# Up-projection of a conditional block in 32x32 diagonal tiles, with weights per block and responses moved to the end

## The chip, the cores and the metric

The kernel runs on one core of one Trainium2 chip. The time is the device time of one execution in microseconds, the median of the runs shown. Five engines work beside each other, each in its own program order, and meet only through semaphores: PE (TensorE: matmuls; its weight loads are listed as PEld), DVE (VectorE), ACT (ScalarE), POOL (GpSimd) and SP, which here only starts DMAs.

## What is computed

The input `x` has 128 batches of 32 tokens of 128 values. Each batch passes through four blocks:

```
rotate:   pairs of values are turned by theta[b] and phi[b]
layer 1:  h = gelu(x @ Wi[e1[b]] + bi);  x1 = LN(x + h @ Wo[e1[b]] + bo) * gamma + beta     (8 experts, 128 -> 512 -> 128)
layer 2:  a = gelu(x1 @ down_W.T + down_b)                                                  (128 -> 32)
          c = a @ expert_W[e2[b]].T + expert_b + domain_emb                                 (16 domains, 32 -> 32)
          x2 = LN(x1 + c @ up_W.T + up_b) * ln_gamma + ln_beta                              (32 -> 128)
layer 3:  gate[b] = a number per batch from the mean of x2 over its tokens and a safety score
          out = x2 + gate[b] * (x2 @ M + row),  M from U, V (made orthonormal column by column) and resp_w
```

## The kernel before

**Front.** From the expert ids the kernel works out slots that put the batches of one layer-1 expert side by side, four batches to a window. The windows number W = 38. An indirect DMA of POOL (`gather`, L266) fetches the rows of x in slot order, four windows to a block; ACT (`turn_a`) and DVE (`turn_b`, L611) rotate them and PE transposes them (`x_turn`, L826). `wo`, the second weights of all eight experts (2048 KB), is fetched whole at the start; `wi` is fetched window by window by SP into four buffers.

**Window loop.** For each window w PE does `turn(w - 4)` (a transpose of a finished window, L865), `to_hidden(w)` (four matmuls with `wi`, L838) and `to_tokens(w - 1)` (a transpose of x, a bias and four matmuls with `wo`, L851 to L856). ACT does the gelu (L431). DVE and POOL do the layer norm: statistics L642 and L649 and result `y1` (L658) on DVE, the power -0.5 (L291) on POOL. Beside it runs one step per window of the orthonormalisation of U and V, a chain in which each link waits for the one before: a shuffle of DVE (L646), a power of POOL (L279), three small operations and an update of DVE (L662 to L670), then the next shuffle. POOL does its gathers (L266) in the same order list.

**Drain.** When the windows are done, the 128 batches, now in order of their numbers, pass through layers 2 and 3 in NQ = 8 groups of 16 batches (512 tokens, four column blocks g of 128). For group i, with its function in the code:

- PE `down` (L956, result for 4 row blocks of 32, side by side), ACT `hidden` (gelu, L466), PE `expert` (bias L970 and 16 matmuls of 32x32 on the diagonal blocks of the array, L975).
- ACT `spread` (L460): four copies, one per row block, put the domain products into `eobd`, a tensor that is zero off its diagonal blocks. PE `up`: four transposes of `x1T` into a bank (L985), then four full matmuls of `eobd` with the up weights (L989). The two groups in flight have two banks, `UP`.
- DVE statistics (L741, L745, L753, L754), POOL power and product (L315, L318), ACT `normalize` (L475) out of the bank into `y2`. The bank is free for group i + 2 after that.
- PE `back` (four transposes, L999), ACT `x2_T` (L485), DVE `pool_sum` (L716), PE `gate` (L1009), ACT `gate_h1` (L445), PE `strength` (L1029), ACT `gate_tanh` (L452), DVE `strengths` (L723). `gate(i)` waits for the tanh of group i - 1.
- POOL scales and shifts `y2` into `x2k` (L326, L328). PE `response` (L1020 and four matmuls, L1023), DVE `finish` (L734) into one of two buffers `oS`, POOL starts the store (L333).

Each engine goes through these in a loop over t that is written out by hand; the order inside one t and the offset of each function set which group it works on. This order, not a planner, decides what waits behind what.

## Time and profile before

| | us |
|---|---|
| median of 3 runs | 166.0 (165.58 to 166.88) |
| the profiled execution | 165.54 |
| its span, first to last instruction | 163.7 |

| engine | busy us (share of the span) |
|---|---|
| PE | 143.2 (87%) |
| PE weight loads | 131.5 (80%) |
| DVE | 110.9 (68%) |
| ACT | 108.0 (66%) |
| POOL | 107.6 (66%) |

The front lasts until 18.77, the window loop until 110.50 (the first L956 row of the drain), the drain until the end. The shares are means over these three, which have different limits. In a timeline row the first number is the start, the second the time until the last of the merged instructions ends; a matmul row's end is modelled, and the next instruction starts before it. How long an instruction keeps its engine is therefore read from the start of the next row. Matmuls of f32 take two passes, so four matmuls show as x8. The granted clock shows 1.00 for 2.4 GHz and 0.50 for 1.2 GHz; in the first microseconds it shows 1.00 although matmuls there last twice as long as later.

### The profile page before, as it was taken

The numbers are of one execution on the slowest core, as the hardware profiler recorded it, in microseconds if no ns is written. First come the engines' busy times: TensorE is split into PE (matmuls) and PEld (weight loads), VectorE is DVE, ScalarE is ACT, GpSimd is POOL, SyncE is SP. The second block draws the span as 40 slices with busy tenths as digits, with TensorE's granted clock in tenths as the row PEclk, the third lists the DMA queues.
The fourth block names the chain that finished last, engine by engine and source line by source line (L and its number), as shares of the span: only waits on it lengthen the run. The fifth ranks groups of instructions, "written<-read, shape, count | busy, mean of one in ns | idle before, by whom it ended". The sixth has DMA issues, their size and how long they took to land.

```text
span 163.7 us, 4769 instructions
## 1 busy us (share of the span) xinstructions
PE 143.2 (87%) x1433; PEld 131.5 (80%) x1433; DVE 110.9 (68%) x523; ACT 108.0 (66%) x333; POOL 107.6 (66%) x208
## 2 busy tenths in 40 slices
PE   6769699999999999999999999998879999755800
PEld 2458599999999999999999999885668998655700
DVE  0658757778887878878788878422547987472820
ACT  3043646948878787968878768456799997855400
POOL 5154127877878787887877753231289998999952
PEclk9999999999999999999999999999999999987965
DMA  4999425582956955453544331000000021011131
GB/s 86 389 381 356 158 83 173 166 288 72 289 165 150 227 153 181 130 175 100 179 128 132 99 115 58 5 0 4 4 0 4 2 70 64 6 64 64 64 128 64
DMA packets 12970, 20.37 MB, mean 124 GB/s; under 512 B 5849, under 2 KB 6290, under 8 KB 12818
## 3 DMA queue, kind: packets, MB, share of 16 engines
q1 hardware_dynamic: 10892, 14.30, 28.0%
q0 software_dynamic: 1584, 5.24, 9.0%
q10 hardware_dynamic: 470, 0.53, 1.2%
q8 instruction: 12, 0.20, 0.5%
q14 instruction: 12, 0.10, 0.2%
HBM read 17.16 MB, written 2.65 MB: 121 GB/s over the span
## 4 chain that ended last, share of the span: by engine, by line
PE 68%; POOL 14%; ACT 4%; issue 4%; DVE 4%; DMA 3%; POOLq 1%; ACTq 0%; DVEq 0%
PE bank L838 22%; PE bank L856 22%; POOL x2k L328 4%; POOL out L333 4%; PE bank L865 3%; DMA xg<-in_x,gi 3%; PE bank L826 3%; POOL x2k L326 3%; PE bank L851 3%; POOL ln2s L315 3%; PE bank L989 2%; PE bank L776 2%; ACT y L475 1%; PE bank L853 1%; ACT eobd L460 1%
## 5 line engine op out<-in xcount | busy, mean ns | idle before, releaser
L431 ACT ACTIVATE hT<-bank,vecW 128x128 f32<-128x128 f32 x152 | 43.5, 370 | 2.6 <-PE bank L838 2.1
L838 PE MATMUL bank<-xT,wi 128*128 128x128 f32 x304 | 42.2, 284 | 0.8 <-ACT xT L380 0.8
L856 PE MATMUL bank<-wo,hT 128*128 x304 | 42.3, 282 | 0.0
L838 PEld LDWEIGHTS bank<-xT,wi 128*128 128x128 f32 x304 | 38.8, 200 | 1.1 <-issue 1.1
L856 PEld LDWEIGHTS bank<-wo,hT 128*128 128x128 f32 x304 | 37.1, 192 | 0.5
L279 POOL TENSOR_TENSOR gsv<-Zp,phalf 64x1 f32<-64x1 f32 x32 | 22.9, 715 | 19.3 <-DVE Zp L646 19.1
L414 ACT ACTIVATE x1T<-bank,vecW 128x128 f32 x38 | 17.5, 460 | 13.9 <-PE bank L865 13.9
L291 POOL TENSOR_TENSOR rstd<-ve,mhalf 128x1 f32<-128x1 f32 x38 | 20.9, 551 | 3.2
L611 DVE SCALAR_TENSOR_TENSOR xr<-xg,tr,xr 128x128 f32<-128x128 f32 x40 | 16.5, 425 | 0.7 <-ACT xr L374 0.7
L642 DVE BATCH_NORM_STATS2 bst<-bank 128x6 f32<-128x128 f32 x38 | 10.9, 287 | 7.6 <-PE bank L856 7.5
L658 DVE TENSOR_SCALAR y<-bank,mv,rstd 128x128 f32<-128x128 f32 x38 | 15.1, 397 | 0.6 <-POOL rstd L291 0.6
L475 ACT ACTIVATE y<-bank,ln2s 128x128 f32<-128x128 f32 x32 | 12.0, 459 | 4.5 <-POOL ln2s L318 4.5
L288 POOL TENSOR_SCALAR ve<-mv 128x1 f32<-128x1 f32 x38 | 7.3, 192 | 10.4 <-DVE mv L649 10.4
L266 POOL DMA_INDIRECT xg<-in_x,gi x10 | 10.1, 1014 | 4.1 <-issue 1.6
L315 POOL TENSOR_TENSOR ln2s<-ln2s,mhalf 128x4 f32<-128x4 f32 x8 | 8.2, 1028 | 6.6 <-DVE ln2s L753 6.5
L741 DVE BATCH_NORM_STATS2 bst<-bank 128x6 f32<-128x128 f32 x32 | 7.1, 286 | 7.6 <-PE bank L989 7.4
L865 PE MATMUL bank<-cst,y 128*128 128x128 f32 x38 | 11.4, 299 | 0.1
L380 ACT ACTIVATE xT<-bank 128x512 f32<-128x512 f32 x10 | 6.0, 597 | 7.9 <-PE bank L826 7.9
L662 DVE TENSOR_SCALAR gsv<-gsv 64x1 f32<-64x1 f32 x32 | 4.7, 146 | 9.2 <-POOL gsv L279 6.3
L328 POOL TENSOR_TENSOR x2k<-x2k,lnr 128x512 f32<-128x512 f32 x8 | 10.1, 1266 | 0.6
L851 PE MATMUL bank<-cst,xT 128*128 128x128 f32 x38 | 10.5, 276 | 0.0
L999 PE MATMUL bank<-cst,y 128*128 128x128 f32 x32 | 5.4, 293 | 5.4 <-ACT y L475 5.4
(209 smaller groups left out, 288.5 us busy)
## 6 DMA issues: line engine op xcount, KB each, us to landing
wi<-in_l_w SPq DMA_DIRECT2D x38, 256.0 KB, 2.7
wo<-in_l_w SPq DMA_DIRECT2D x1, 2048.0 KB, 10.3
prm<-in_params SPq DMA_DIRECT2D x1, 852.5 KB, 5.9
...
```

What stands on the lines that cost most here:

```text
L279: pool.tensor_tensor(gsv[:, 0:1], Zp[:, w:w + 1], phalf[0:2 * A, :], ALU.pow)\
L291: pool.tensor_tensor(rstd[:, p:p + 1], ve[:, p:p + 1], mhalf[:, 0:1], ALU.pow)\
L328: pool.tensor_tensor(v, v, b2, ALU.add).then_inc(s["x2k_done"], 1)
L414: act.activation(x1T[:, :, bass.ds(at_w, Q * SO)], T1[:, 0:NP].rearrange("p (g k) -> p g k", g=G), ACT.Identity, scale=vecW[:, IC, w:w + 1 ...
L431: act.activation(hT[:, w % 2, c * NP:(c + 1) * NP], half(w, c), ACT.Gelu, bias=vecW[:, c, w:w + 1]).then_inc(s["gelu_done"], 1)
L475: last = act.activation(y2[:, p, g * D:(g + 1) * D], UP[p][:, g * D:(g + 1) * D], ACT.Identity, scale=ln2s[:, p, 1, g:g + 1], bias=ln2s[:, ...
L611: dve.scalar_tensor_tensor(parts4(xr, k % 2)[:, :, o], parts4(xg, k)[:, :, i_], tr[:, k, c:c + 1], parts4(xr, k % 2)[:, :, o], ALU.mult, A ...
L658: dve.tensor_scalar(y1[:, u % NY, :], OT[u % 3][:, 0:NP], mv[:, u % 2, 0:1], rstd[:, u % 2:u % 2 + 1], ALU.subtract, ALU.mult).then_inc(s[ ...
L838: last = mm(half(w, c), wi[:, w % NWI, c * D:(c + 1) * D], xT[:, w, :], start=True, stop=True)
L851: mm(OT[w % 3][:, 0:NP], xT[:, w, :], ident, is_transpose=True, start=True, stop=False)
L856: last = mm(OT[w % 3][:, 0:NP], hT[:, w % 2, c * NP:(c + 1) * NP], wo[:, bass.ds(e, 1), c * D:(c + 1) * D].rearrange("p o d -> p (o d)"), ...
L865: pe.transpose(T1[:, 0:NP], y1[:, w % NY, :], ident).then_inc(s["y1T_done"], 1)
```

## The change

- `up` is split. `residual` makes the four transposes; `up` makes 16 matmuls, one for each of 4 column blocks and 4 row blocks, each 32 rows by 32 columns on the diagonal of the array, with the 32 domain products of a block as weights and the up weights as moving operand. The zero-padded `eobd` and the DMA that cleared it are gone; `eo` is dense with two buffers, and ACT copies it at once (`keep`). The grouping of batches to row blocks is changed so that a copy needs no reordering (`order_t`, `oh2r`, `dW`, `in_group`).
- In the drain every function has a new place. `response` runs one t later than `gate` and the last four come after the loop. `x2T` and `x2k` have a buffer per group, `ln2s` four, and `finish` writes into `x2k`, so `oS` is gone; the store of group t - 5 stands in iteration t, the last five behind the loop. DVE takes the scaling (`scale`) from POOL, and the shift of the last group.
- In the window loop `turn(w - 4)` comes after `to_hidden(w)`, and the fetched blocks are rotated and transposed one window later. `wo` is fetched window by window behind `wi`, 256 KB each, and its index is no longer read from a register on PE.
- In the front `x_turn(0)` comes ahead of `by_order`, the DMA of block 0 and 1 no longer stands behind the wait for the parameters, `turn_b(1)` moves into window 1, and seven small matmuls of zeros (`keep_busy`) are added on PE.

The diff, cut to what the prediction speaks of:

```diff
-            ld(sp, wo[:, :, :], l1_w[:, 1], "ld_wo")
...
 
+                if w == 2:
+                    sp.wait_ge(s["xT_done"], 1)
                 after(sp, "mm1_done", 2 * (w - NWI + 1))
                 ld(sp, wi[:, w % NWI, :], l1_w[:, 0, bass.ds(e, 1), :].rearrange("p o n -> p (o n)"), f"ld_wi{w % NWI}")
-                if w == 6:
-                    sp.wait_ge(s["zeros_done"], 1)
-                    ld(sp, eobd[:, :, :, :, :].rearrange("p g h q o -> p (g h q o)"), zeros[:, :], "eobd_zero")
+                after(sp, "mm2_done", w - NWI + 1)
+                ld(sp, wo[:, w % NWI, :], l1_w[:, 1, bass.ds(e, 1), :].rearrange("p o n -> p (o n)"), f"ld_wo{w % NWI}")
...
+            for k in range(KA):
+                gather(k)
             pool.wait_ge(s["ld_prm"], 16)
             pool.tensor_copy(by_id[:, 1:3], bsafe).then_inc(s["by_id_done"], 1)
-            for k in range(KA):
-                gather(k)
-            for k in range(KA, KE):
-                gather(k)
+            gather(2)
...
-                if w % WB == 0 and w > 0 and w // WB + KE - 1 < NB:
+                if w % WB == 1 and w // WB + KE - 1 < NB:
                     gather(w // WB + KE - 1)
...
-                                        oS[:, k % 2, :], None).then_inc(s[f"out_done{k % 2}"], 16)
-
-
-            for t in range(NQ + 4):
-                if 0 <= t - 4 < NQ:
-                    store(t - 4)
-                if 0 <= t < NQ:
-                    rstd2(t)
-                if 0 <= t - 1 < NQ:
-                    scale_shift(t - 1)
+                                        x2k[:, k, :], None).then_inc(s["out_done"], 16)
+
+            for t in range(NQ):
+                if t >= LAG:
+                    store(t - LAG)
+                rstd2(t)
+                if t >= 1:
+                    shift(t - 1)
+            for k in range(NQ - LAG, NQ):
...
-                if w % WB == 1 and w // WB + 1 < NB:
+                if w == 0:
+                    turn_a(1)
+                if w % WB == 1 and w // WB + 2 < NB:
+                    turn_a(w // WB + 2)
+                if w % WB == 2 and w // WB + 1 < NB:
                     x_T(w // WB + 1)
...
-            def spread(i):
+            def keep(i):
 
                 act.wait_ge(s["eo_mm"], i + 1)
-                after(act, "up_done", i)
-                for q in range(Q):
-                    last = act.activation(eobd[A * q:A * q + A, :, :, q, :], blocks(q), ACT.Copy)
-                last.then_inc(s["eobd_done"], 1)
+                after(act, "up_done", i - 1)
+                act.activation(eo[:, i % 2, :], bk[1][:, 0:H * S], ACT.Copy).then_inc(s["eo_done"], 1)
...
-            for t in range(-1, NQ + 4):
-                if t == 1:
-                    to_order(W - 1)
-                if 0 <= t < NQ:
-                    spread(t)
-                if 0 <= t - 4 < NQ:
+            for t in range(-2, NQ):
+                if 0 <= t + 1 < NQ:
+                    keep(t + 1)
+                if t + 2 < NQ:
+                    hidden(t + 2)
+                if t < 1:
+                    to_order(W - 1 + t)
+                if t == -2:
+                    copies(5)
+                if t >= 1:
+                    normalize(t - 1)
+                if t >= 4:
                     gate_tanh(t - 4)
-                if 0 <= t + 1 < NQ:
-                    hidden(t + 1)
-                if t < 1:
-                    to_order(W - 2 + t)
-                if t == -1:
-                    copies(5)
-                if 0 <= t - 2 < NQ:
-                    x2_T(t - 2)
-                if 0 <= t - 3 < NQ:
+                if t >= 3:
                     gate_h1(t - 3)
-                if 0 <= t - 1 < NQ:
-                    normalize(t - 1)
+                if t >= 1:
+                    x2_T(t - 1)
+            z = NQ - 1
+            gate_tanh(z - 3)
+            gate_h1(z - 2)
+            normalize(z)
+            gate_tanh(z - 2)
+            x2_T(z)
+            gate_h1(z - 1)
+            gate_tanh(z - 1)
+            gate_h1(z)
+            gate_tanh(z)
...
```

The DVE part, with the new functions:

```diff
                     dve.bn_aggr(mv[:, v % 2, :], bst[:, v % 2, :]).then_inc(s["mv_done"], 1)
-                k, r = (w - 1) // WB + 2, (w - 1) % WB
-                if w > 0 and k < NB:
+                k, r = (w - 2) // WB + 2, (w - 2) % WB
+                if w == 1:
+                    for n in range(4):
+                        turn_b(1, n)
+                if w > 1 and k < NB:
                     turn_b(k, r)
...
-                after(dve, f"out_done{p}", 16 * (k // 2))
-                dve.scalar_tensor_tensor(oS[:, p, :], Z3[p][:, :], stt_[:, p:p + 1], x2k[:, k % NK, :], ALU.mult, ALU.add)\
+                dve.wait_ge(s["x2k_done"], min(k + 1, NQ - 1))
+
+                dve.scalar_tensor_tensor(x2k[:, k, :], Z3[p][:, :], stt_[:, k:k + 1], x2k[:, k, :], ALU.mult, ALU.add)\
                    .then_inc(s["o_done"], 1)
...
+            dve.wait_ge(s["ld_rows"], 16 * 2)
+
+            def scale(k):
+
+                dve.wait_ge(s["y2_done"], k + 1)
+                dve.tensor_tensor(x2k[:, k, :].rearrange("p (g d) -> p g d", g=G),
+                                  y2[:, k % 2, :].rearrange("p (g d) -> p g d", g=G), g2, ALU.mult).then_inc(s["x2k_a"], 1)
+
+            def shift(k):
+                v = x2k[:, k, :].rearrange("p (g d) -> p g d", g=G)
+                dve.wait_ge(s["x2k_a"], k + 1)
+                dve.tensor_tensor(v, v, lnr[:, 1, :].rearrange("p (o d) -> p o d", o=1).broadcast_to([NP, G, D]), ALU.add)\
+                   .then_inc(s["shift_done"], 1)
+                dve.wait_ge(s["shift_done"], 1)
+
+            for t in range(NQ):
+                statistics(t)
+                variance(t)
+                if t >= 2:
+                    pool_sum(t - 2)
+                if t >= 1:
+                    scale(t - 1)
+                if t >= 4:
                     strengths(t - 4)
-                if 0 <= t - 4 < NQ:
                     finish(t - 4)
-                if 0 <= t < NQ:
-                    statistics(t)
-                if 0 <= t < NQ:
-                    variance(t)
+            z = NQ - 1
+            strengths(z - 3)
+            pool_sum(z - 1)
+            finish(z - 3)
+            strengths(z - 2)
+            scale(z)
+            shift(z)
+            pool_sum(z)
+            finish(z - 2)
+            strengths(z - 1)
+            finish(z - 1)
+            strengths(z)
+            finish(z)
...
```

The PE part:

```diff
+            def keep_busy(n):
+
+                for _ in range(n):
+                    mm(bk[0][:, 0:NP], zeros[:, 0:NP], zeros[:, 0:NP], start=True, stop=True)
...
+            keep_busy(2)
...
+            keep_busy(2)
...
+            x_turn(0)
             by_order()
-            x_turn(0)
             pe.wait_ge(s["tr_done"], 1)
             pe.wait_ge(s["gi_done"], 2)
             for w in range(W + 1):
+                if w < W:
+                    to_hidden(w)
                 if 0 <= w - 4 < W:
                     turn(w - 4)
-                if w < W:
-                    to_hidden(w)
+                if w % WB == 2 and w // WB + 1 < NB:
+                    x_turn(w // WB + 1)
...
                     to_tokens(w - 1)
-                if w % WB == 1 and w // WB + 1 < NB:
-                    x_turn(w // WB + 1)
...
-            def up(i):
+            def residual(i):
                 u = UP[i % 2]
                 if i == 1:
                     pe.wait_ge(s["y1_done"], W)
@@ -984,10 +1011,15 @@
                 for g in range(G):
                     mm(u[:, g * D:(g + 1) * D], x1T[:, g, SO * QB * i:SO * QB * (i + 1)], ident, is_transpose=True,
                        start=(g == 0), stop=False, skip_group_check=True)
-                pe.wait_ge(s["eobd_done"], i + 1)
+
+            def up(i):
+                u = UP[i % 2]
+                pe.wait_ge(s["eo_done"], i + 1)
                 for g in range(G):
-                    last = mm(u[:, g * D:(g + 1) * D], eobd[:, g, :, :, :].rearrange("p h q o -> p (h q o)"), ut4,
-                              start=False, stop=(g == G - 1), skip_group_check=True)
+                    for h in range(H):
+                        rows = slice(A * h, A * h + A)
+                        last = mm(u[rows, g * D:(g + 1) * D], eo[rows, i % 2, g * Q * SO:(g + 1) * Q * SO], ut4[rows, :],
+                                  start=False, stop=(g == G - 1), skip_group_check=True)
                 last.then_inc(s["up_done"], 1)
...
-            for t in range(-1, NQ + 4):
-                if t == 1:
-                    turn(W - 1)
-                if 0 <= t < NQ:
-                    expert(t)
+            for t in range(-2, NQ):
+                if t >= 0:
+                    up(t)
                 if 0 <= t + 1 < NQ:
-                    down(t + 1)
+                    expert(t + 1)
+                if t + 2 < NQ:
+                    down(t + 2)
                 if t < 1:
-                    turn(W - 2 + t)
-                if 0 <= t - 4 < NQ:
+                    turn(W - 1 + t)
+                if t >= 4:
                     strength(t - 4)
-                if 0 <= t - 2 < NQ:
-                    back(t - 2)
-                if 0 <= t < NQ:
-                    up(t)
-                if 0 <= t - 3 < NQ:
+                if t >= 3:
                     gate(t - 3)
-                if 0 <= t - 3 < NQ:
-                    response(t - 3)
+                if t >= 4:
+                    response(t - 4)
+                if 0 <= t + 1 < NQ:
+                    residual(t + 1)
+                if t >= 1:
+                    back(t - 1)
+            z = NQ - 1
+            strength(z - 3)
+            gate(z - 2)
+            response(z - 3)
+            strength(z - 2)
+            back(z)
+            gate(z - 1)
+            response(z - 2)
+            strength(z - 1)
+            gate(z)
+            response(z - 1)
+            strength(z)
+            response(z)
...
```

One iteration of the drain on PE, before (group numbers are not in the names; `hid` and `dW` are the hidden values and domain weights, `y` is `y2`, `cst` the identity, L956 is `down`, L1029 `strength`, L999 `back`, L985 and L989 `up`, L1009 `gate`):

```order
L975 MATMUL bank<-hid,dW 32x32 x16
L956 MATMUL bank<-x1T,prm 32x4x4x8 [waits hid_done,x1T_done]
L956 MATMUL bank<-x1T,prm 32x4x4x8 x3
L1029 MATMUL bank<-prm,h 128x1 [waits h1_done]
L999 MATMUL bank<-cst,y 128x128 [waits x2T_done,y2_done]
L999 MATMUL bank<-cst,y 128x128 x3
L985 MATMUL bank<-cst,x1T 128x128 [waits y2_done]
L985 MATMUL bank<-cst,x1T 128x128 x3
L989 MATMUL bank<-prm,eobd 128x128 [waits eobd_done]
L989 MATMUL bank<-prm,eobd 128x128 x3
L1009 MATMUL bank<-pooled,prm 128x16 [waits tanh_done,pool_done]
```

The same on PE now (L981 `down`, L1061 `strength`, L1041 `gate`, L1052 and L1055 `response`, L1012 `residual`, L1031 `back`, L1021 `up`):

```order
L981 MATMUL bank<-x1T,prm 32x128 [waits hid_done,x1T_done]
L981 MATMUL bank<-x1T,prm 32x128 x3
L1061 MATMUL bank<-prm,h 128x1 [waits h1_done]
L1041 MATMUL bank<-pooled,prm 128x16 [waits tanh_done,pool_done]
L1052 MATMUL bank<-rb,ones 128x512 [waits y1_done,x2T_done,post_cp,rb3_done]
L1055 MATMUL bank<-M,x2T 128x128 x4
L1012 MATMUL bank<-cst,x1T 128x128 [waits y2_done]
L1012 MATMUL bank<-cst,x1T 128x128 x3
L1031 MATMUL bank<-cst,y 128x128 [waits x2T_done,y2_done]
L1031 MATMUL bank<-cst,y 128x128 x3
L1021 MATMUL bank<-prm,eo 32x128 [waits eo_done]
L1021 MATMUL bank<-prm,eo 32x128 x15
```

`gate` stood behind `up`; now `gate` and `response` stand ahead of the transposes of the next group, and all of that behind `down`.

One iteration of the drain on ACT, before (`stg` is the tanh, `h` the first gate layer, `y` the normalising):

```order
L460 ACTIVATE eobd<-bank 32x16x8 [waits up_done,eo_mm]
L460 ACTIVATE eobd<-bank 32x16x8 x3
L452 ACTIVATE stg<-bank,hb 128x1 [waits st_done,st_mm]
L466 ACTIVATE hid<-bank,db4s 128x128 [waits eo_mm,down_done]
L485 ACTIVATE x2T<-bank,prm 128x512 [waits pool_done,z_done3,y2T_done]
L445 ACTIVATE h<-bank,prm 128x128 [waits st_mm,h1_mm]
L475 ACTIVATE y<-bank,ln2s 128x128 [waits x2k_a,y2T_done,nmr2_done]
L475 ACTIVATE y<-bank,ln2s 128x128 x3
```

The same on ACT now:

```order
L447 ACTIVATE eo<-bank 128x128 [waits up_done,eo_mm]
L452 ACTIVATE hid<-bank,db4s 128x128 [waits eo_mm,down_done]
L461 ACTIVATE y<-bank,ln2s 128x128 [waits x2k_a,y2T_done,nmr2_done]
L461 ACTIVATE y<-bank,ln2s 128x128 x3
L440 ACTIVATE stg<-bank,hb 128x1 [waits st_mm]
L433 ACTIVATE h<-bank,prm 128x128 [waits h1_mm]
L468 ACTIVATE x2T<-bank,prm 128x512 [waits y2T_done]
```

The normalising stood last and the tanh second; now the normalising stands directly behind `hid`, the tanh behind the normalising.

## Rows read from the trace of the kernel before

**Rows 1.** Busy time by stretch: us, PE, PEld, DVE, ACT, POOL busy, granted clock, DMA.
```profile
33.00:60.00 27.00, 27.00 (x249) 26.64 (x248) 22.75 (x119) 21.17 (x68) 21.05 (x51) 1.00 0.69 197
...
143.00:148.00 5.00, 3.29 (x22) 3.09 (x22) 3.82 (x14) 3.06 (x8) 4.61 (x5) 0.82 0.14 52
```

**Rows 2.** Chain of waits, start of the program: start, us, what.
```profile
8.92 5.09 DMA xg<-in_x,gi
...
18.77 2.04 PE bank L838 x8
```

**Rows 3.** Timeline of PE, one round of the drain: start, duration.
```profile
127.98 1.06 PE L989 MATMUL bank<-prm,eobd 128*128 128x128 f32 x8
128.88 0.29 PE L1009 MATMUL bank<-pooled,prm 128*128 128x16 f32 x2
129.02 0.38 PE L1020 MATMUL bank<-rb,ones 128*128 128x512 bf16 x1
129.23 1.05 PE L1023 MATMUL bank<-M,x2T 128*128 128x128 f32 x8
130.22 0.24 PE L970 MATMUL bank<-in_group,brow 128*32 128x128 bf16 x4
130.39 0.45 PE L975 MATMUL bank<-hid,dW 32*32 32x32 f32 x32
130.77 0.43 PE L956 MATMUL bank<-x1T,prm 128*32 128x128 f32 x8
...
131.37 0.63 PE L999 MATMUL bank<-cst,y 128*128 128x128 f32 x4
131.84 0.60 PE L985 MATMUL bank<-cst,x1T 128*128 128x128 f32 x4
132.28 1.06 PE L989 MATMUL bank<-prm,eobd 128*128 128x128 f32 x8
```

**Rows 4.** Timeline of PE, later places of the drain.
```profile
120.18 1.16 PE L989 MATMUL bank<-prm,eobd 128*128 128x128 f32 x8
...
141.68 1.16 PE L989 MATMUL bank<-prm,eobd 128*128 128x128 f32 x8
...
147.25 1.91 PE L1023 MATMUL bank<-M,x2T 128*128 128x128 f32 x8
```

**Rows 5.** Timeline of ACT in the drain.
```profile
132.05 0.26 ACT L452 ACTIVATE stg<-bank,hb 128x1 f32<-128x1 f32 x1
132.21 0.36 ACT L466 ACTIVATE hid<-bank,db4s 128x128 f32<-128x128 f32 x1
132.46 0.78 ACT L485 ACTIVATE x2T<-bank,prm 128x512 f32<-128x512 f32 x1
...
139.15 1.50 ACT L475 ACTIVATE y<-bank,ln2s 128x128 f32<-128x128 f32 x4 [0.99 <-POOL ln2s L318]
140.53 1.09 ACT L460 ACTIVATE eobd<-bank 32x128 f32<-32x128 f32 x4
```

**Rows 6.** Timeline of POOL in the drain.
```profile
141.84 1.06 POOL L333 DMA_INDIRECT out<-oS,row_i  x1 [0.16 <-issue]
...
145.61 1.27 POOL L328 TENSOR_TENSOR x2k<-x2k,lnr 128x512 f32<-128x512 f32 x1
147.04 1.05 POOL L333 DMA_INDIRECT out<-oS,row_i  x1 [0.16 <-issue]
...
159.99 0.95 POOL L333 DMA_INDIRECT out<-oS,row_i  x1 [1.63 <-DVE oS L734]
```

**Rows 7.** Timeline of DVE and POOL in the window loop.
```profile
76.21 0.21 DVE L646 STREAM_SHUFFLE Zp<-Z 64x64 f32<-64x64 f32 x1
...
78.37 1.01 POOL L266 DMA_INDIRECT xg<-in_x,gi  x1 [0.17 <-issue]
78.39 0.21 DVE L646 STREAM_SHUFFLE Zp<-Z 64x64 f32<-64x64 f32 x1
...
81.12 0.22 DVE L646 STREAM_SHUFFLE Zp<-Z 64x64 f32<-64x64 f32 x1
```

180 lines of the change are left out of this document (80 added, 100 removed).

## The prediction

> **What bounds the kernel now.** I read the busy time by stretch first, then the chain of waits, then the timelines of single engines.
>
> In the window loop PE has no idle time, but busy is not the same as bound: from 33 to 60 us PE is busy for all 27.00 us while the DMA engines are busy for 0.69 of the time [rows 1]. The shuffles that open each step of the orthonormalisation come every 2.18 us (76.21 to 78.39), and 2.73 us apart where POOL has a gather of 1.01 us in its list (78.39 to 81.12) [rows 7]. Three at 2.18 and one at 2.73 are 9.27 us for four windows. That DVE and POOL chain, not PE alone, paces the middle of the loop, because DVE does the windows' norm in the same list.
>
> The drain has three limits one after another. Up to group 5 PE is full: one round from `up` to the next `up` is 127.98 to 132.28, 4.30 us [rows 3]. Later POOL's list of store, power, scale and shift takes over: two stores are 141.84 to 147.04, 5.20 us, apart [rows 6]. There PE is busy for only 3.29 of 5.00 us and its clock is granted at 0.82 [rows 1]; the response at 147.25 lasts 1.91 us for the same x8 that takes 1.05 at 2.4 GHz [rows 3, 4], so it ran at 1.2 GHz. Group 7's `up` starts at 141.68 [rows 4], and the last store is issued at 159.99 [rows 6], 18.3 us behind it.
>
> **What `up` costs.** Before, four full matmuls keep PE from 127.98 to 128.88, 0.90 us, 0.22 each [rows 3]. Now there are 16 of the same 128 moving columns. The trace has no 32x32 matmul of that length. The lower bound is four blocks wholly side by side, 4 x 0.22 = 0.89; the upper is one after another, 16 x 0.22 = 3.56. The nearest row is `expert`: 16 diagonal matmuls of 32 columns, that is 0.056 each, keep PE from 130.39 to 130.77, 0.38 us [rows 3]. In turn they would need 0.89; four abreast need 0.22, and 0.16 is left for filling and changing the shape. I take 0.89 + 0.16 = 1.05. The Trainium skill speaks against the change here ("TensorEngine Tiling (Array Packing)", section "Restrictions and Gotchas"): different row tiles cannot access the same PSUM bank at the same time, and the new `up` sends its four row blocks into one bank. By that rule the sum would take 3.56 in place of 1.05. `expert` also writes one bank with four row blocks, and its 0.38 us are no serial 0.89, so the trace does not bear the rule out for this shape.
>
> **What ACT gets back.** Four copies of `eobd` keep it for 1.09 us [rows 5]; one dense copy is taken at a quarter, 0.27. That is 0.8 us for each group, and `up(0)` can start about 0.5 earlier.
>
> **What the new order costs.** This is the main term. From iteration 4 on, PE's list is up, expert, down, strength, gate, response, residual, back. ACT's is keep, hidden, normalize, tanh. Two waits tie them into a ring. `hidden` of group t+2 waits for `down`, and `normalize` of group t-1 stands behind it although its own input has long been ready. `gate` on PE waits for the tanh, which stands behind `normalize`, and response, residual, back and the next `up` all stand behind `gate`. One turn, in row order: up 1.05; expert 0.17 + 0.38; down until its result 0.43; hidden 0.25 (132.21 to 132.46); normalize 1.38 (139.15 to 140.53); tanh 0.26; gate 0.14 and response 0.21 + 0.98 + residual 0.44 + back 0.47 [rows 3, 5]. Sum 6.16. Where `gate` does not yet wait (iterations 2 and 3) the ring is up, expert, down, hidden, normalize to its end 1.50, residual, back: 4.7.
>
> Group 2's `up` is now at 120.18 [rows 4], held by the first group's norm; that stays, less the 0.4 of the faster copy: 119.8. Two turns of 4.7 give 129.2 for group 4, and three of 6.16, the last without `hidden`, give 147.4 for group 7, against 141.68 [rows 4]: 5.7 us later. In that ring POOL has 1.27 less for the scale it lost [rows 6] and never leads. DVE's `scale` is not in the trace; between nothing and POOL's 1.27 it lies beside PE's responses.
>
> **The tail.** From group 7's `up`, before: 18.3 us to the last store. Now one more turn without hidden and residual (1.05 + 1.38 + 0.26 + 0.14 + 1.19 + 0.47 = 4.5), then on ACT a transposed copy 0.78, a tanh 0.26, a first gate layer of the size of `hidden` 0.36 and the last normalize 1.50 (2.9), then back 0.47, three responses 3.6 with their gates and strengths some 1.5, and the last `finish`, of 512 columns like the transposed copy, 0.78 [rows 3, 5]: 13.8. The stores behind it are short enough: 1.05 each [rows 6]. So the tail gives back 4.5 and the drain loses 5.7 - 4.5 = 1.2 us, with PE at 2.4 GHz throughout.
>
> **The clock.** In each turn of 6.16 PE works 4.3 and waits 1.9. That is 70% busy, near the 3.29 of 5.00 of the stretch at 0.82 [rows 1]. There the slow response cost little, since POOL led; in the new ring PE's work is on the path. A turn loses between nothing and, at 0.82 throughout, 0.18 x 6.16 = 1.1 us; over some eight turns and the tail 0 to 10 us. I take a quarter, 2.5: the one stretch that went slow before came after an idle time of this size, and another like it did not.
>
> **Front and window loop.** The first gather is on the chain for 5.09 us from 8.92 [rows 2]. Without the 2 MB of `wo` beside it, it lands sooner; the bounds are nothing and 5.09. In the row at 18.77 the first four matmuls last 2.04 us [rows 2], where x8 lasts 1.06 at 2.4 GHz; if `keep_busy` brings the clock up sooner, two windows save up to 1 us each. But the orthonormalisation starts from `by_order`, which is now behind `x_turn(0)`; one gather more is in the loop (0.55, [rows 7]), and `turn_b(1)` stands inside step 1. Moving `turn` behind `to_hidden` gives its wait four matmuls, 0.9 us [rows 3], once. I take 0.7 us of gain for both stages, with bounds of +1.5 and -4. The `wo` loads double the weight traffic; 0.69 [rows 1] leaves little room in the stretch to 60 us, and I cost that at nothing, as four buffers give some three windows of lead; without that lead it costs up to 1.5 us, which is the upper bound just named. The register reads that PE loses for `wo` cost nothing: matmuls follow each other without a gap.
>
> **Sum.** 165.54 of the profiled execution, -0.7 front and loop, +1.2 ring and tail, +2.5 clock: 168.5. That execution lies 0.5 below the median of 166.0. I predict **168.5**.
>
> **Rivals.**
>
> - *The same ring, a full clock.* Nothing is lost to the clock and the front gives 1 to 2: 164.5 to 166. For it: PE is never idle for more than 2 us in a turn. Against it: the stretch at 0.82. Chance 0.22.
> - *Faster: the front ends sooner.* The gather without `wo` and early full clock move the first window forward by 3 to 4 us, and the steps of U and V start as early. It decides from 3 us on (165.54 + 1.2 - 3 = 163.7). It would give 162 to 164. Against it: the DVE list of step 1. Chance 0.15.
> - *The row blocks take turns at their bank.* Every turn grows by 3.56 - 1.05 = 2.5, eight times 20 us: about 188. This is the case of the skill's rule ("TensorEngine Tiling (Array Packing)"). Against it stands `expert`'s 0.38 [rows 3]. Chance 0.05.
> - *Forecast:* the ring of 6.2 with some turns at 1.2 GHz, 167 to 174. Chance 0.58.
>
> The range 163.8 to 173.8 leaves out the 0.05 of the bank, most of the faster case and the far end of the clock. A change under 1% (1.7 us) can't be told from none by such runs. Chances: faster 0.15; within 1% 0.25 (the full clock, and a little of the forecast); slower 0.60.
>
> **What would show it.** In the profile after: the 16 matmuls of `up` keep PE for near 1.05 (about 3.5 if they take turns). Groups 4 to 7 start their `up` some 6.2 apart, and in each turn PE idles before `gate` with ACT's tanh as releaser, and ACT idles before `hid` with `down` as releaser. `up` of group 7 starts near 147.4 less the gain of the front. POOL has idle time in each turn. The granted clock falls to 0.50 once or more in the drain. If the starts of `up` stay 4.3 to 5.2 apart, the ring is wrong, and so is the forecast. If the first window starts before 16, the faster case holds.

## The result: slower, and by four times what was forecast

| | us |
|---|---|
| before, median of 4 runs | 166.44 (165.58 to 167.52) |
| after, median of 4 runs | 177.71 (175.17 to 180.29) |
| ratio, 95% interval | 1.059 (1.043 to 1.075) |
| profiled execution of after, its span | 177.45, 175.6 |

Between the two profiled executions the span grew by 11.9 us, from 163.7 to 175.6. Four marks on PE's timeline cut it into pieces: the first window's first projection, the first down-projection (L956 before, L981 after), group 0's `up`, and group 7's `up` (L989 before, L1021 after).

| piece | before | after | change |
|---|---|---|---|
| start to first window | 18.77 | 18.32 | -0.4 |
| first window to first down-projection | 91.73 | 94.63 | +2.9 |
| first down-projection to `up` of group 0 | 2.95 | 2.67 | -0.3 |
| `up` of group 0 to `up` of group 7 | 28.23 | 41.90 | +13.7 |
| `up` of group 7 to the end of the span | 22.0 | 18.1 | -3.9 |

The forecast had -0.7 for the first two together, -0.5 for the third, +6.2 for the fourth at the full clock and 2.5 more for the clock, and -4.5 for the last: 3.0. So the tail is near the forecast, the ring is longer, the clock cost more, and the window loop, where a small gain stood, lost.

Executions of one kernel differ by up to 3%: medians below are over all of them and ratios over the faster ones, and the profiled executions of the two single repairs in section 5, of which only the window loop is read, and of section 8 are among the slower ones.

### The profile page after: what moved, and what is told of

The parts are those of the page before. It is cut to its first block, busy times and chain, and to the rows that moved or that the text cites. A ratio compares the mean times of both kernels' runs of the same rounds, so it can differ in the third digit from the quotient of the medians.

```text
span 175.6 us, 5088 instructions
## 1 busy us (share of the span) xinstructions
PE 152.0 (87%) x1641; PEld 137.9 (79%) x1641; DVE 112.1 (64%) x533; ACT 101.2 (58%) x309; POOL 97.9 (56%) x199
## 4 chain that ended last, share of the span: by engine, by line
PE 71%; ACT 11%; DMA 7%; issue 5%; SPq 3%; POOL 1%; POOLq 1%; DVE 1%; ACTq 0%
PE bank L869 17%; PE bank L883 15%; DMA wi<-in_l_w 7%; ACT y L461 6%; PE bank L1021 5%; PE bank L1055 3%; PE bank L1012 3%; PE bank L806 2%; PE bank L1031 2%; SPq L173 2%; PE bank L800 2%; PE bank L891 2%; PE bank L1000 2%; PE bank L981 2%; PE bank L878 2%
## 5 line engine op out<-in xcount | busy, mean ns | idle before, releaser
L869 PE MATMUL bank<-xT,wi 128*128 128x128 f32 x304 | 43.0, 287 | 1.4 <-DMA wi<-in_l_w 1.2
L883 PE MATMUL bank<-wo,hT 128*128 128x128 f32 x304 | 42.7, 284 | 0.0
L308 POOL TENSOR_TENSOR ln2s<-ln2s,mhalf 128x4 f32<-128x4 f32 x8 | 8.2, 1023 | 16.8 <-DVE ln2s L749 16.8
L737 DVE BATCH_NORM_STATS2 bst<-bank 128x6 f32<-128x128 f32 x32 | 7.1, 285 | 13.8 <-PE bank L1021 13.8
L321 POOL DMA_INDIRECT out<-x2k,row_i x8 | 8.4, 1048 | 9.7 <-DVE x2k L730 9.6
L468 ACT ACTIVATE x2T<-bank,prm 128x512 f32<-128x512 f32 x8 | 6.2, 777 | 13.0 <-PE bank L1031 13.0
L461 ACT ACTIVATE y<-bank,ln2s 128x128 f32<-128x128 f32 x32 | 12.0, 460 | 0.0
L730 DVE SCALAR_TENSOR_TENSOR x2k<-bank,stt_,x2k 128x512 f32<-128x512 f32 x8 | 6.0, 750 | 8.5 <-issue 6.8
L316 POOL TENSOR_TENSOR x2k<-x2k,lnr 128x512 f32<-128x512 f32 x7 | 8.9, 1265 | 3.4 <-DVE x2k L759 3.4
L891 PE MATMUL bank<-cst,y 128*128 128x128 f32 x38 | 10.6, 279 | 0.0
```

What stands on the lines that cost most here:

```text
L461: last = act.activation(y2[:, p, g * D:(g + 1) * D], UP[p][:, g * D:(g + 1) * D], ACT.Identity, scale=ln2s[:, r, 1, g:g + 1], bias=ln2s[:, ...
L869: last = mm(half(w, c), wi[:, w % NWI, c * D:(c + 1) * D], xT[:, w, :], start=True, stop=True)
L883: last = mm(OT[w % 3][:, 0:NP], hT[:, w % 2, c * NP:(c + 1) * NP], wo[:, w % NWI, c * D:(c + 1) * D], start=False, stop=(c == IC - 1))
L891: pe.transpose(T1[:, 0:NP], y1[:, w % NY, :], ident).then_inc(s["y1T_done"], 1)
```

## The profile after

**The window loop has holes.** The whole of PE's timeline from the first window to the first down-projection has four idle times of 0.5 us or more. Each row: start, duration until the last of the merged instructions ends, engine, line, operation, and in brackets the idle time ahead of it and what ended it.

```profile
36.28 0.22 PE L943 MATMUL bank<-prm,oh2r 18*32 18x32 f32 x2 [0.79 <-ACT xT L368]
...
62.28 1.16 PE L869 MATMUL bank<-xT,wi 128*128 128x128 f32 x8 [0.66 <-DMA wi<-in_l_w]
68.11 1.16 PE L869 MATMUL bank<-xT,wi 128*128 128x128 f32 x8 [0.50 <-DMA wi<-in_l_w]
...
102.53 0.21 PE L899 MATMUL bank<-cst,Zs 64*32 64x64 f32 x1 [0.69 <-ACT xT L368]
```

They are 2.64 us of the 2.9 lost. Two are for the weights `wi`, two for ACT's copy of transposed rows, `xT`. Before, PE had no such hole between its first window and the first down-projection; [rows 1] shows this for 33 to 60. Busy times by stretch show what the DMA engines do meanwhile (columns: length, PE, PEld, DVE, ACT, POOL busy, granted clock, DMA share, GB/s):

```profile
33.00:45.00 12.00, 11.21 (x112) 10.96 (x111) 9.50 (x50) 8.62 (x28) 9.10 (x21) 1.00 0.80 259
45.00:60.00 15.00, 14.91 (x134) 14.64 (x133) 12.87 (x65) 11.89 (x40) 11.81 (x30) 1.00 0.98 289
60.00:75.00 15.00, 13.70 (x119) 13.06 (x118) 11.65 (x59) 10.66 (x36) 11.35 (x26) 1.00 0.99 273
```

For thirty microseconds the DMA engines are busy 0.98 and 0.99 of the time, where before they were at 0.69 over 33 to 60 [rows 1]. That is a full resource, no longer a lead of three windows.

**The ring is there.** One turn of the drain on PE, from group 4's `up` to group 5's:

```profile
135.68 1.08 PE L1021 MATMUL bank<-prm,eo 32*32 32x128 f32 x32
137.23 0.43 PE L981 MATMUL bank<-x1T,prm 128*32 128x128 f32 x8
137.59 0.38 PE L1061 MATMUL bank<-prm,h 128*128 128x1 f32 x2
139.78 0.58 PE L1041 MATMUL bank<-pooled,prm 128*128 128x16 f32 x2 [1.81 <-ACT stg L440]
...
140.58 1.92 PE L1055 MATMUL bank<-M,x2T 128*128 128x128 f32 x8
142.29 1.04 PE L1012 MATMUL bank<-cst,x1T 128*128 128x128 f32 x4
143.14 0.62 PE L1031 MATMUL bank<-cst,y 128*128 128x128 f32 x4
143.70 1.07 PE L1021 MATMUL bank<-prm,eo 32*32 32x128 f32 x32
...
150.09 1.07 PE L1021 MATMUL bank<-prm,eo 32*32 32x128 f32 x32
151.10 0.24 PE L995 MATMUL bank<-in_group,brow 128*32 128x128 bf16 x4
```

and the same turn on ACT:

```profile
137.38 0.28 ACT L447 ACTIVATE eo<-bank 128x128 f32<-128x128 f32 x1 [0.82 <-PE bank L1000]
137.73 0.37 ACT L452 ACTIVATE hid<-bank,db4s 128x128 f32<-128x128 f32 x1
137.99 1.50 ACT L461 ACTIVATE y<-bank,ln2s 128x128 f32<-128x128 f32 x4
139.36 0.28 ACT L440 ACTIVATE stg<-bank,hb 128x1 f32<-128x1 f32 x1
```

(Some rows of PE between the second and the last `up` are left out.) PE has done its expert, down and strength and then stands for 1.81 us before the gate (L1041) for ACT's tanh (`stg`, L440), which stands behind the 1.37 us of the normalisation (L461). The normalisation in turn stands behind `hid`, which starts at 137.73, 0.07 after `down` ends (137.23 + 0.43). Then gate, response (L1052, L1055), transposes (L1012, L1031) and the next `up` follow in one chain. `up` keeps PE from 150.09 to the next instruction at 151.10, 1.01 us (1.05 forecast), for its x32 short matmuls in four row blocks.

**The clock falls in four of the seven turns.** The response at 140.58 takes 1.71 us until the next row, where the same x8 takes 0.89 at 2.4 GHz. The granted clock in stretches of half a microsecond (length, PE busy, granted clock, DMA share, GB/s):

```profile
139.00:139.50 0.50, 0.00 (x0) 1.00 0.00 0
139.50:140.00 0.50, 0.21 (x2) 0.77 0.00 0
140.00:140.50 0.50, 0.50 (x3) 0.50 0.00 0
...
153.50:154.00 0.50, 0.24 (x2) 0.50 0.00 0
```

It falls to 0.50, 1.2 GHz, at the end of an idle time of 1.81 us, stays there for about 3.5 us, in which PE works, and comes back. It falls again near 153.4, at the end of an idle time of 1.73, and near 122.7 and 129.5, 0.6 and 1.0 us after PE has gone back to work from idle times of 1.88. In the turn 143.70 to 150.09, with an idle time of 1.81 as well, it does not, and that turn takes 6.39 us where the one shown takes 8.02. Idle times of this length thus bring the fall in some turns only, and the spread of the runs after (5 us, against 2 before) fits that.

**The tail.** The last store is issued at 171.81, 14.3 us behind group 7's `up` at 157.52. Forecast were 13.8; before it was 18.3.

```profile
157.52 1.08 PE L1021 MATMUL bank<-prm,eo 32*32 32x128 f32 x32
```

```profile
171.81 0.96 POOL L321 DMA_INDIRECT out<-x2k,row_i  x1 [0.30 <-DVE x2k L730]
```

## The experiments

My theory after the result: the ring sets the drain and its idle times bring the clock down; in the loop the weights of two kinds fill the DMA engines, and two steps of PE wait for a copy that used to be early. Its rivals: the 32x32 tiles cost more than they show, the order on ACT is not what binds, the clock is off the path. Ratios are to the kernel before in runs on the same chip; medians of different sections are from different chips, so small differences between sections are read from the ratios.

### 1. The tiles alone

Built on the kernel before: the new grouping of batches, one dense copy, 16 tiles; loop, weights and the drain's order as before.

```diff
-                for q in range(Q):
-                    last = act.activation(eobd[A * q:A * q + A, :, :, q, :], blocks(q), ACT.Copy)
+                act.activation(eo[:, i % 2, :], bk[1][:, 0:H * S], ACT.Copy).then_inc(s["eo_done"], 1)
...
-                    last = mm(u[:, g * D:(g + 1) * D], eobd[:, g, :, :, :].rearrange("p h q o -> p (h q o)"), ut4,
+                    for h in range(H):
+                        rows = slice(A * h, A * h + A)
+                        last = mm(u[rows, g * D:(g + 1) * D], eo[rows, i % 2, g * Q * SO:(g + 1) * Q * SO], ut4[rows, :],
```

> The kernel before with one part of the change alone: the products of a group in four row blocks by token group, one dense copy of them on ACT, and the up-projection in 16 tiles of 32x32 weights; weights, window loop, the drain's order on every engine and the scale on POOL stay as before. Theory (the tiles cost nothing and the slower time is the new order's): the dense copy gives up to 0.5 us at the first ups, where PE waited 0.18 and 0.29 for it, the middle rounds stay at PE's 4.3 and the last at POOL's 5.2; time 1 to 2 us below the kernel before, at 164 to 166. Rival (the tiles are part of what costs): up keeps PE well over 1.05 or the drain grows; 168 or more.

Measured: 165.43 us, ratio 0.995 (0.992 to 0.998), a gain of 0.8 us. The tiles and the dense copy together, which give the change its name, are slightly good; all the loss is in what came with them. `up` of group 0 to that of group 7 takes 27.75 us here (114.34 to 142.09) against 28.23.

```profile
128.61 1.08 PE L990 MATMUL bank<-prm,eo 32*32 32x128 f32 x32
129.61 0.40 PE L1010 MATMUL bank<-pooled,prm 128*128 128x16 f32 x2
...
133.21 1.08 PE L990 MATMUL bank<-prm,eo 32*32 32x128 f32 x32
...
142.09 1.07 PE L990 MATMUL bank<-prm,eo 32*32 32x128 f32 x32
```

One thing here was not expected. The middle rounds, in which PE has no idle time, do not stay at 4.30 us; they take 4.60 (128.61 to 133.21). `up` takes 0.10 more than the four full matmuls did (1.00 against 0.90), the gate directly behind it 0.11 more and the transposes directly ahead of it 0.09 more. So the tiles by themselves cost PE 0.3 us in a round where it is full, and the gain lies ahead of the first `up` (0.28) and in the other rounds, the last above all (4.28 in place of 5.11).

### 2. The order of the tiles

```diff
-                for g in range(G):
-                    for h in range(H):
+                for h in range(H):
+                    for g in range(G):
                         rows = slice(A * h, A * h + A)
```

> The changed kernel with the two loops of up exchanged: the four matmuls of one row block stand one behind the other, and the row blocks change four times only; the same 16 matmuls into the same places. Theory (tiles run side by side only if neighbours in the list are of different tiles, since matmuls start in the order of the list): up, now 1.01, takes near 16 x 0.22 = 3.56, at least 2.9; each turn of the drain grows by 2 to 2.5 and the time goes to 188 to 197. Rival (the four tiles work off the list on their own, whatever its order): up stays at 1.0 to 1.2 and the time at 175 to 180.

Measured: 201.9 us (two runs), ratio 1.214 (1.204 to 1.224), above the time expected, as many of the long `up`s ran at 1.2 GHz. The same 16 matmuls keep PE from 114.50 to 116.88, 2.38 us at 2.4 GHz, in place of 1.01, and 4.43 at 1.2 GHz:

```profile
114.50 2.46 PE L1021 MATMUL bank<-prm,eo 32*32 32x128 f32 x32
116.88 0.24 PE L995 MATMUL bank<-in_group,brow 128*32 128x128 bf16 x4
```

```profile
134.60 4.49 PE L1021 MATMUL bank<-prm,eo 32*32 32x128 f32 x32
139.03 0.30 PE L995 MATMUL bank<-in_group,brow 128*32 128x128 bf16 x4
```

So the order in the list decides: 0.063 us for each matmul where neighbours are of different row blocks, 0.15 where four of one block follow each other. The first is less than a matmul takes in a row of one block, so tiles do run side by side there. The Trainium skill ("TensorE: Matmul & The Clock Gate", section "Part 3: Packing small matmuls — row/col tiling") says that matmuls start and end strictly in the order of the list; the trace agrees in kind, as the order matters. My lower bound of 2.9, four matmuls of 0.22 one after another in each block less the overlap at three changes, was too high all the same: 2.38 over 16 is 0.15 each. Why a matmul in one 32x32 tile takes less than the 0.22 of a full one with as many columns is open.

The 1.01 with rows inside also settles the rival of the bank. Four row blocks write one bank there in 0.063 us each, and the rule cited in the prediction ("TensorEngine Tiling (Array Packing)", section "Restrictions and Gotchas", of the Trainium skill), by which different row tiles could not do so at the same time, is not borne out for this shape.

### 3. The normalisation first

```diff
             for t in range(-2, NQ):
+                if t >= 1:
+                    normalize(t - 1)
                 if 0 <= t + 1 < NQ:
                     keep(t + 1)
...
-                if t >= 1:
-                    normalize(t - 1)
                 if t >= 4:
                     gate_tanh(t - 4)
```

> The changed kernel with one move on ACT: in each turn of the drain the normalisation of the group before stands first, ahead of the copy of the expert output and of the hidden Gelu; nothing else. Theory of the ring (the normalisation stands behind the hidden Gelu though its own input is long ready, and the tanh and the gate stand behind the normalisation): the 1.4 to 1.5 us of it leave the ring, PE's idle time before the gate falls from 1.8 to under 0.6, the starts of up are 4.2 to 5.0 apart from group 3 on where they are 6.0 to 8.0 now, and the stretches at a granted clock of 0.50 between 118 and 158 us shrink from four to at most one. Group 7's up starts at 146 to 150 (now 157.5), and the kernel takes 166 to 170. Rival (the statistics, not the order on ACT, release the normalisation): it is late at the head of the list and holds the copy back; the starts of up stay at 6 or more and the time at 175 or more.

Measured: 164.06 us, ratio 0.980 (0.969 to 0.990): 13.6 us less than the changed kernel by the medians (13.2 by the ratios) and 1% to 3% below the kernel before, by two lines that move on ACT. One turn:

```profile
133.78 1.07 PE L1021 MATMUL bank<-prm,eo 32*32 32x128 f32 x32
...
136.79 0.37 PE L1041 MATMUL bank<-pooled,prm 128*128 128x16 f32 x2 [0.71 <-ACT stg L440]
...
139.07 1.07 PE L1021 MATMUL bank<-prm,eo 32*32 32x128 f32 x32
```

```profile
134.57 1.50 ACT L461 ACTIVATE y<-bank,ln2s 128x128 f32<-128x128 f32 x4
135.94 0.29 ACT L447 ACTIVATE eo<-bank 128x128 f32<-128x128 f32 x1
136.10 0.40 ACT L452 ACTIVATE hid<-bank,db4s 128x128 f32<-128x128 f32 x1
136.35 0.29 ACT L440 ACTIVATE stg<-bank,hb 128x1 f32<-128x1 f32 x1
```

The idle time before the gate is 0.71, not 1.81. The granted clock is 1.00 from 118 to 158 us; there is no turn at half speed. `up` of group 7 starts at 144.10, 2 us ahead of the range expected, and so the time is 2 us below its range: the three turns from group 1 to group 4 take 4.15, 3.36 and 3.36. The turns after them are 5.29 us, a little over the 5.0 expected: normalise (134.57), copy, hidden, tanh (136.35) and gate still stand in one chain, since the tanh comes last in ACT's turn. Section 7 takes that away. The rival, by which the statistics release the normalisation, is out: its row has no idle time ahead of it.

### 4. The clock, with the ring left as it is

```diff
+            def fill(t):
+                if t == 1:
+                    pe.wait_ge(s["x1T_done"], W)
+                after(pe, "x2T_done", t - 1)
+                for _ in range(7):
+                    mm(bk[3][:, 0:NP], zeros[:, 0:NP], zeros[:, 0:NP], start=True, stop=True)
...
+                if t >= 4:
+                    fill(t)
                 if t >= 3:
                     gate(t - 3)
+                if 1 <= t < 4:
+                    fill(t)
```

> The changed kernel with seven matmuls of zeros (128 columns each, 0.22 us each at the full clock, 1.55 together) on PE in each turn of the drain from 1 on, at the place where PE idles 1.4 to 1.9 us for the normalisation or the tanh; they write a bank that holds nothing at that time. All else as changed. Theory of the clock (the idle times in the ring bring TensorE to 1.2 GHz for about 3.5 us four times, and the work there lies on the path): the granted clock stays at 1.00 from 113 to 157 us, the slow ups and responses (1.9 us) take 1.0 again, the starts of up are 6.0 to 6.5 apart and group 7's up starts at 152 to 154; time 172 to 174. Rival (the clock costs little on the path, the ring is simply longer than forecast): clock at 1.00, but up of group 7 within 1.5 of 157.5 and the time at 176 or more.

Measured: 171.72 us, ratio 1.029 (1.021 to 1.038), at the low end of what was expected. The clock stays at 1.00 from 113 to 158 us, and the starts of `up` show the ring by itself:

```profile
127.75 1.08 PE L1021 MATMUL bank<-prm,eo 32*32 32x128 f32 x32
132.64 1.07 PE L1021 MATMUL bank<-prm,eo 32*32 32x128 f32 x32
139.06 1.07 PE L1021 MATMUL bank<-prm,eo 32*32 32x128 f32 x32
```

```profile
151.42 1.07 PE L1021 MATMUL bank<-prm,eo 32*32 32x128 f32 x32
```

The turns are 4.90 (from 117.96 to 122.86), 4.89 and 4.89, then 6.42, 6.40 and 5.96. The zeros do not lengthen them: the one long turn of the changed kernel without a fall takes 6.39 (143.70 to 150.09). From `up` of group 0 to that of group 7 it is 36.07 us: 7.8 more than before, from the order alone. The changed kernel's 41.90 is 5.8 more, and that is the clock. By the medians it is 6.0, by the ratios 5.0.

### 5. The window loop

Two kernels take one cause each. In the first the second weights of all experts are loaded whole at the start again:

```diff
+            ld(sp, wo[:, :, :], l1_w[:, 1], "ld_wo")
             sp.wait_ge(s["ew_done"], 1)
...
-                after(sp, "mm2_done", w - NWI + 1)
-                ld(sp, wo[:, w % NWI, :], l1_w[:, 1, bass.ds(e, 1), :].rearrange("p o n -> p (o n)"), f"ld_wo{w % NWI}")
```

> The changed kernel with the second weights of all experts loaded whole at the start again, as before the change; all else as changed. In its trace PE idles 0.66 us before 62.28 and 0.50 us before 68.11, with a DMA of wi as releaser, and the DMA engines are 0.98 to 0.99 busy from 45 to 75 us. Theory (the loads for each window fill the DMA engines, and the first weights come late): both idle times go, the DMA share in 45 to 75 falls to near the 0.72 and 0.46 of the kernel before, and the first down-projection, now at 112.95, starts 1.0 to 1.4 earlier, less up to 0.4 that the front loses by having 2 MB beside the first gather again: 111.6 to 112.3. Time 176 to 177.5. Rival (the late loads come from the queue's order of waits or the traffic does not matter): the idle times stay and the first down-projection stays within 0.3 of 112.95.

Measured: 177.94 us (173.62 to 178.87), no change that can be told. Both idle times for `wi` are gone, and the DMA engines are at 0.73 from 45 to 60 and 0.49 from 60 to 75 us. But the first down-projection is at 112.76, not at 112.3 or earlier, since the first window starts at 19.43 in place of 18.32. From window to down-projection it takes 93.33 us against 94.63: 1.3 gained, and 1.1 lost in the front, where I had expected 0.4. Both waits for the copy are still there, 0.80 and 0.69.

In the second the copy goes first:

```diff
+                if w % WB == 2 and w // WB + 1 < NB:
+                    x_T(w // WB + 1)
                 if w < W:
 
                     after(act, "mm2_done", w - 1)
...
-                if w % WB == 2 and w // WB + 1 < NB:
-                    x_T(w // WB + 1)
```

> The changed kernel with one move on ACT: in every fourth window the copy of the transposed rows (x_T) stands before that window's four Gelus, no longer behind them. Theory (moving the transposes of the rows one window later put them right ahead of two steps on PE that wait for their copy): the idle times of 0.79 us before 36.28 (the bias rows) and 0.69 us before 102.53 (the first step behind the orthonormalisation) fall to 0.1 or less, and the first down-projection starts 1.3 to 1.5 earlier than 112.95, at 111.5 to 111.7. Time 176 to 176.5. Rival (the copy is not what PE waits for, or the Gelus then come late): no gain, or a new idle time before the second projection of each fourth window, first down-projection at 112.7 or later.

Measured: 176.36 us, ratio 1.057 (1.048 to 1.067), no difference from the changed kernel's 1.059. Both idle times for `xT` are gone, as the theory has it, but the first down-projection again is at 112.76, not at 111.7. PE reached the limit of the DMA engines sooner and now waits for `wi` four times, 2.28 us in place of 1.16 (sections 3 and 4, with the changed kernel's loop, have 0.7 and 0.8):

```profile
59.28 1.16 PE L869 MATMUL bank<-xT,wi 128*128 128x128 f32 x8 [0.48 <-DMA wi<-in_l_w]
...
62.45 1.16 PE L869 MATMUL bank<-xT,wi 128*128 128x128 f32 x8 [0.79 <-DMA wi<-in_l_w]
65.75 1.16 PE L869 MATMUL bank<-xT,wi 128*128 128x128 f32 x8 [0.48 <-DMA wi<-in_l_w]
68.66 1.16 PE L869 MATMUL bank<-xT,wi 128*128 128x128 f32 x8 [0.53 <-DMA wi<-in_l_w]
```

Most of the 1.48 us that the copy freed went into the other wait; the loop is 94.47 us long, against 94.63 in the changed kernel and 93.99 and 94.35 in sections 3 and 4, which have the same loop. That is no gain. With both repairs and the normalisation first:

> The changed kernel with three repairs together: second weights whole at the start, the copy of the rows ahead of the Gelus in each fourth window, the normalisation first in ACT's turn of the drain. Each repair of the window loop alone left the first down-projection at 112.76: with the weights whole, 18 to 33 us ran at a mean granted clock of 0.77; with the copy first, the idle times for wi grew from 1.16 to 2.28 us. Theory (two limits one behind the other in the window loop, the copy's waits and the late weights; only both repairs give the time back): no idle time over 0.3 us from 24 to 110 us, first down-projection at 110.0 to 111.0 where the clock is full at the start (1.3 later where not), and the time 1.5 to 2.5 below the run with the normalisation alone, 161.5 to 162.5. Rival (something else in the new loop costs it): first down-projection at 112.4 or later, time 164.

Measured: 163.18 us, ratio 0.983 (0.977 to 0.990). The first window starts at 19.34, the first down-projection at 111.06: 91.72 us for the loop, where the kernel before takes 91.73. One idle time of 0.53 us is left, with PE's own issue as releaser. Some 0.8 us of this comes from the start, though, where the first matmuls take twice as long as later: the third window starts 5.04 behind the first, where it was 5.80 before and 5.79 in the changed kernel. In the second profiled execution of section 7, with the same window loop, it starts 6.07 behind (20.04 to 26.11), and the loop takes 92.33. So the two repairs give back 2.3 to 2.9 of the 2.9 us, and up to 0.6 stays open.

The gain over section 3 is smaller than the 1.5 to 2.5 expected: 0.9 by the medians, and none that the ratios show (0.983 against 0.980). In the profiled executions the first down-projection is 1.3 us earlier (111.06 against 112.32): the loop gives 2.3, and the front, with `wo` whole, takes 1.0 back. With `wo` whole the first window of the new front starts at 19.34 to 20.04 in five profiles; without, at 18.29 to 18.33 in five and at 17.50 in section 2's.

### 6. Can the front have both?

> As the kernel with the gate first, and the whole load of the second weights (2 MB) issued behind the landing of the first gather and behind the first weights of two windows, no longer at the very start. Theory (beside the first gather the 2 MB cost the front the 1.0 us between a first window at 18.32 in the changed kernel and 19.34 with the weights whole; behind it they still land before the first second projection at 23.4): first window at 18.2 to 18.6, the second projection of window 0 without a new wait, the first down-projection 0.7 to 1.0 earlier, time 158.0 to 158.4. Rival (2 MB need 7 us at 300 GB/s and land too late): PE waits for wo before the first second projection, and the time is the same or up to 3 more.

```diff
-            ld(sp, wo[:, :, :], l1_w[:, 1], "ld_wo")
...
                 if w == 2:
-                    sp.wait_ge(s["xT_done"], 1)
+                    sp.wait_ge(s["ld_x0"], 16)
+                    ld(sp, wo[:, :, :], l1_w[:, 1], "ld_wo")
```

Measured: 160.77 us, ratio 0.962 (0.955 to 0.969), against 159.78 and 0.957 (0.951 to 0.963) for its base, the kernel of section 7, on the same chip: no gain, and no loss that the ratios tell. The first window did start at 18.33, and the rival's wait is there too:

```profile
24.44 0.45 PE L882 MATMUL bank<-cst,xT 128*128 128x128 f32 x1 [1.90 <-DMA wo<-in_l_w]
```

The DMA engines moved 296 to 378 GB/s from 12 to 24 us, so the 2 MB and the first weights together could not be there by 22.5, when PE wants them. The load that the front is spared has to be paid a little later.

### 7. The gate taken out of the ring

```diff
             for t in range(-2, NQ):
+                if t >= 4:
+                    strength(t - 4)
                 if t >= 0:
                     up(t)
...
             for t in range(-2, NQ):
+                if t >= 4:
+                    gate_tanh(t - 4)
                 if t >= 1:
                     normalize(t - 1)
```

(and the two old places deleted; the three repairs of section 5 are in).

> As the kernel with three repairs, and the gate taken out of the ring as well: strength stands at the head of PE's turn, ahead of up, and the tanh at the head of ACT's, ahead of the normalisation. With the normalisation alone moved, a turn from group 4 on is 5.3 us, of which normalise, copy, hidden, tanh, gate, response, residual, back and the start of up are one chain. Theory (the rest of the ring is the tanh behind the normalisation): PE's idle time of 0.71 before the gate goes, the starts of up are 4.3 to 4.7 apart for groups 4 to 7, group 7's up comes 2.4 to 4 earlier than in the kernel with three repairs, time 158 to 160. Rival (DVE or POOL, or the statistics, pace it at about 5.2 now): turns of 5.0 or more, and the time within 1 of the kernel with three repairs.

Measured: 159.04 us, ratio 0.956 (0.950 to 0.962). It beats the kernel before by 4.4% and the changed one by 18.7 us (17 by the ratios). Once more, on the chip of section 6:

> The kernel with three repairs and the gate first once more, unchanged, as the measure for the two that follow on the same chip. All theories: 158.5 to 159.5, turns of 4.35 us for groups 4 to 7.

Measured: 159.78 us, ratio 0.957 (0.951 to 0.963), 0.3 above its range. PE has no idle time before the gate, and the turns are 4.35 and 3.99, the last with one `down` less:

```profile
131.89 1.08 PE L1028 MATMUL bank<-prm,eo 32*32 32x128 f32 x32
133.81 0.39 PE L1048 MATMUL bank<-pooled,prm 128*128 128x16 f32 x2
...
136.24 1.08 PE L1028 MATMUL bank<-prm,eo 32*32 32x128 f32 x32
...
140.23 1.08 PE L1028 MATMUL bank<-prm,eo 32*32 32x128 f32 x32
```

### 8. The scale back on POOL

```diff
             def shift(k):
                 v = x2k[:, k, :].rearrange("p (g d) -> p g d", g=G)
+                pool.wait_ge(s["y2_done"], k + 1)
+                pool.tensor_tensor(v, y2[:, k % 2, :].rearrange("p (g d) -> p g d", g=G), g2, ALU.mult).then_inc(s["x2k_a"], 1)
...
-                if t >= 1:
-                    scale(t - 1)
...
+            dve.wait_ge(s["x2k_done"], NQ - 1)
             scale(z)
```

> As the kernel with the gate first, and the scale of the residual rows back on POOL for seven of the eight groups, as before the change, no longer on DVE. POOL's turn there is power 1.04, product 0.19, shift 1.27 and store 1.05, 3.6 us with the gaps in a turn of 4.35; one more operation of 1.27 makes it 4.9. Theory (moving the scale to DVE is worth what POOL's list then lacks, but only since the ring on PE and ACT is gone): the starts of up are 4.8 to 5.2 apart for groups 4 to 7, time 1.5 to 3 above the kernel with the gate first. Rival (POOL has slack, as the power waits for DVE in each turn): turns stay within 0.2 of 4.35 and the time within 1.

Measured: 165.64 us, ratio 0.987 (0.981 to 0.992). The ratio is 0.030, or 5 us, above that of its base on the same chip, more than I expected, and in another place. The `up`s stay 4.3 apart (132.03, 136.38, 140.69), as the rival has it. But POOL's list is full, with stores 5.22 us apart (140.71, 145.93), the 5.20 of [rows 6], and each norm starts later, with POOL as releaser:

```profile
138.00 1.51 ACT L464 ACTIVATE y<-bank,ln2s 128x128 f32<-128x128 f32 x4 [0.69 <-POOL ln2s L310]
...
143.22 1.50 ACT L464 ACTIVATE y<-bank,ln2s 128x128 f32<-128x128 f32 x4 [1.61 <-POOL ln2s L310]
```

The norm has slack in each turn, and the delay grows in it unseen until the `up`s end. Group 7's power then starts at 147.01, 6.3 us behind its `up`, against 2.7 us in the base, and from 146 to 159 us the granted clock is 0.50, where the base has 1.00 until 155. The tail from group 7's `up` is 23.4 us long in this execution, against 16.8. Part of that goes with the clock: of the ten executions the two with the highest mean clock, 0.975, take 163.17 and 163.45 us, the profiled one, at 0.913, 165.92. How the rest divides between POOL's list and the last scale on DVE, which waits for POOL here, was not measured.

## Why the prediction was wrong

The direction was right, and so was the mechanism named for the drain. The time, 168.5 with a range to 173.8, was not, and the change came out at 11.9 us where I had 3.0. Of the 8.9 us between them the clock's term is 3.3 (2.5 forecast, 5.8 measured), front and window loop are 3.2, where the mechanism was missed too, the ring's turns are 1.6, and tail and first `up` 0.8. Step by step:

- **`up` in tiles, 1.05:** held, 1.01. I priced nothing for its neighbours, which take 0.2 more (section 1), and I had not seen that it rests on the order of the two loops (section 2).
- **The copy, 0.27 in place of 1.09, and `up(0)` 0.5 earlier:** 0.28, and 0.3 earlier.
- **The ring, 6.16 and 4.7:** it is there as described. Its turns are 6.4 and 4.9 (section 4). From the tanh's start to the gate's it takes 0.43 us (147.38 to 147.81) where the sum has 0.26; down, gate and back are 0.06 or 0.07 longer each, the response 0.09 shorter. From group 0 to group 7 I had 34.4 us (147.4 less 113.45 - 0.5); at the full clock it is 36.07. Of these 1.6 us, 1.0 lies in the five turns that I priced and 0.7 in the start. I left `up` of group 2 where it was, "held by the first group's norm", and counted two turns of the short ring. There were three: the turn from group 1 to group 2 is 4.90 too, where it was 3.68.
- **The clock, 2.5:** this step failed in size. It cost 5.8 us (section 4). My reason for taking a quarter of the bound was that before one stretch fell and another like it did not. But in the ring every turn has the idle time, and all the work behind it is on the path; four falls of 3.5 us at half speed can cost up to 7 us, of which 5.8 show. I had the bound of 10 in the text and let the range end at 173.8, although 165.5 + 1.2 + 10, with the loop's own bound of 1.5, is 178.2: the range did not take in the bounds of its own terms.
- **Front and loop, -0.7:** this step failed in kind, +2.5. The front gained 0.4. The loads of `wo` were costed at nothing, "as four buffers give some three windows of lead". A lead in buffers hides latency, not a lack of bandwidth: with the engines at 0.69 before, twice the weights filled them while the other loads lasted (0.98, 0.99), and PE waited 1.2 us, or 2.3 once the copy was out of the way. The bound of 1.5 was near; the value was not. And 1.5 us I did not price at all: moving `x_turn` and `x_T` one window later put them directly ahead of the bias rows (L943) and of the first step behind the orthonormalisation (L899), which both wait for `xT`. Section 5 shows both parts, and that mending the copy alone moves most of its time into the other wait.
- **The tail, -4.5:** near, -4.0.
- **What would show it:** the gate waiting for the tanh, POOL's idle times before its stores and the clock at 0.50 are all there. ACT's wait for `down` before `hid` is there as well, though in the turns it shows as idle time of its own only once (0.31 us). In the others ACT idles 0.82 us or more ahead of the copy, for expert, and `hid` follows 0.35 behind the copy as `down` ends, where it follows 0.16 behind in section 3.

The rivals: the row blocks taking turns at their bank is out, the early front is out (18.32, no earlier than 16), the same ring at a full clock is section 4, but at 171.7, not at 164.5 to 166, since ring and loop were both longer than in the sum; the argument for it, PE never idle for more than 2 us in a turn, held (1.88 at most), and the clock fell all the same.

Of the 11.9 us, 7.8 are thus the order in the drain, 5.8 the clock that it brings down, 2.9 the window loop, and 4.6 are given back by tail, front and copy.
